# A graph layer whose first three row tiles are multiplied in fp32 as they land

### What is the reference?

```python
# x: 2048 x 256, adj: 2048 x 2048 of 0 and 1
attn_a = sigmoid(concat([adj @ x, x], 1) @ Wa.T + ba)        # attn_b the same with Wb, bb
h = x @ W_sa
scores = (h @ a_sa[0, :256])[:, None] + (h @ a_sa[0, 256:])[None, :]
e = where(adj != 0, exp(-leaky_relu(scores, 0.01)), 0)
x_a = (e / (sum(e, 1, keepdims=True) + 1e-5)) @ h
x_b = adj @ (x @ W_gcnb) + b_gcnb
out = layernorm(x + sigmoid(attn_a * x_a + attn_b * x_b))
```

### What does the change do?

Three things change in the opening. Chunk 0 (three tiles) is no longer split before its products: its two feature halves and w's two halves are four loads, and each tile is multiplied as fp32 data, two products a tile, as soon as a half is there. Chunk 1 has three tiles instead of four and chunk 2 five; chunk 1's maximum is now found on VectorE and its sum over partitions taken on TensorE between the fp32 products, while chunk 0's goes to GpSimd. Chunk 0's high and low halves are still made, for the small products alone, but late: after r_hi of tile 3 and r_lo of tile 4. The points at which the small work is done move (SMALL_AFTER 3 to 6, S6_AFTER 8 to 9, and others), and the warming products at the start are 8, not 11, with none between the sums.

```diff
-CUT = (0, 3, 7, 11, 16)
+CUT = (0, 3, 6, 11, 16)
-SMALL_AFTER = 3
-S6_AFTER = 8
-COLS_AFTER = 5
-EXPO_AFTER = 7
+SMALL_AFTER = 6
+S6_AFTER = 9
+COLS_AFTER = 6
+EXPO_AFTER = 8
-WARM = 11
-BRIDGE = (2, 4)
+WARM = 8
 # SyncE
-            for c in range(NC):
-                if c == 1:
-                    sp.dma_start(w_f[:], w_rhs).then_inc(w_loaded, 16)
+            for k in range(KT):
+                sp.dma_start(x_t[:, first_half(k)], xT[:, first_half(k)]).then_inc(x0_loaded[k], 16)
+                sp.dma_start(w_f[:, k, :], w_rhs[:, k, :]).then_inc(w_loaded[k], 16)
+            for c in range(1, NC):
                 sp.dma_start(x_t[:, cols(c)], xT[:, cols(c)]).then_inc(x_loaded[c], 16)
 # GpSimd
-            top_of_x(1)
+            top_of_x(0)
 # ScalarE
+            sum_of_x(0)
             act.wait_ge(scale_w_set, 1)
             for k in range(KT):
                 nc.scalar.activation(w_hi[:, k, :], w_f[:, k, :], ACT.Copy,
                                      scale=scale_w[:, 0:1]).then_inc(wh_done, 1)
-            sum_of_x(1)
-            x_high(1)
+            sum_of_x(2)
             sum_of_x(3)
             x_high(2)
-            act.wait_ge(v_done, 1)
-            nc.scalar.copy(w6[:, :, 4:6], ...).then_inc(v_copied, 1)
 ...
             for t in range(JT):
                 act.wait_ge(r_done, t + 1)
                 nc.scalar.activation(halves(r_hi, t), r_bank(t), ACT.Copy, scale=down(t)).then_inc(rh_done, 1)
                 if t == 1:
+                    act.wait_ge(v_done, 1)
+                    nc.scalar.copy(w6[:, :, 4:6], ...).then_inc(v_copied, 1)
+                if t == 2:
                     x_high(3)
+                if t == 3:
+                    x_high(0)
 # VectorE (the order; before: chunk 0's maximum, w's, both scales, x_hi of 0, w_low, x_low(0), ...)
+            for k in range(KT):
+                dve.wait_ge(w_loaded[k], 16)
+                nc.vector.tensor_reduce(peaks_w[:, k:k + 1], w_f[:, k, :], ...).then_inc(peak_w_done, 1)
             dve.wait_ge(top_w_done, 1)
+            nc.vector.reciprocal(scale_w[:, 0:1], sum_w).then_inc(scale_w_set, 1)
+            peak_of_x(1)
             w_low(0)
+            dve.wait_ge(top_x_done[1], 1)
+            nc.vector.reciprocal(scale_x[:, 1:2], sum_x).then_inc(scale_x_set[1], 1)
 ...
+            nc.vector.tensor_scalar(x_hi[:, cols(1)], x_t[:, cols(1)], scale_x[:, 1:2], None,
+                                    ALU.mult).then_inc(xh_done[1], 1)
             w_low(1)
             x_low(1)
             scale_of_x(2)
 ...
             x_low(2)
+            scale_of_x(3)
 ...   # after r_lo of tile t
-                if t == 0:
+                if t == 1:
                     small_peak()
-                if t == 1:
+                if t == 2:
                     small_split()
+                if t == 3:
                     x_low(3)
+                if t == 4:
+                    x_low(0)
 # TensorE
+            def raw_product(t, k):
+                ins = nc.tensor.matmul(r_banks[t][:], x_t[:, feats(k, t)], w_f[:, k, :], start=(k == 0),
+                                       stop=(k == KT - 1))
+                if k == KT - 1:
+                    ins.then_inc(r_done, 1)
+
+            for k in range(KT):
+                pe.wait_ge(x0_loaded[k], 16)
+                pe.wait_ge(w_loaded[k], 16)
+                for t in range(CUT[1]):
+                    raw_product(t, k)
+                    if k == 0 and t == 1:
+                        ...   # both halves' maxima of w summed over partitions, top_w_done
+                    if k == 1 and t == 0:
+                        ...   # chunk 1's maximum summed over partitions, top_x_done[1]
-                for t in range(CUT[1]):
+                for t in range(CUT[1], CUT[2]):
                     ins = x_product(t, i)
 ...
```

More of the change, by code:

```diff
@@ L93, in graph_layer @@
         peaks_x = sb("peaks_x", [P, NC], F32)
-        peaks_w = sb("peaks_w", [P, 2], F32)
+        peaks_w = sb("peaks_w", [P, KT + 1], F32)
         least = sb("least", [P, 1], F32)
@@ L97, in graph_layer @@
         top_w = sb("top_w", [P, 2], F32)
-        scale_x = sb("scale_x", [P, NC + 1], F32)
+        scale_x = sb("scale_x", [P, NC], F32)
         r_down = sb("r_down", [P, NC], F32)
@@ L159, in graph_layer @@
         v_loaded = sem("v_loaded")
-        w_loaded = sem("w_loaded")
+        w_loaded = [sem(f"w_loaded{k}") for k in range(KT)]
+        x0_loaded = [sem(f"x0_loaded{k}") for k in range(KT)]
         misc_loaded = sem("misc_loaded")
@@ L244, in cols, with first_half @@
             return slice(KT * CUT[c] * P, KT * CUT[c + 1] * P)
+        def first_half(k):
+            return slice(k * CUT[1] * P, (k + 1) * CUT[1] * P)
         def feats(k, t):
@@ L317, in top_of_x @@
             def top_of_x(c):
+                to = c if c else NC
                 pool.wait_ge(peak_x_done[c], 1)
-                nc.gpsimd.partition_all_reduce(top_x[:, c:c + 1], peaks_x[:, c:c + 1], P,
+                nc.gpsimd.partition_all_reduce(top_x[:, to:to + 1], peaks_x[:, c:c + 1], P,
                                                MAXABS).then_inc(top_x_done[c], 1)
-            top_of_x(1)
+            top_of_x(0)
             load_adj(0)
@@ L327, in _ @@
             pool.wait_ge(peak_6_done, 1)
-            nc.gpsimd.partition_all_reduce(top_w[:, 1:2], peaks_w[:, 1:2], P, ADD).then_inc(top_6_done, 1)
+            nc.gpsimd.partition_all_reduce(top_w[:, 1:2], peaks_w[:, KT:KT + 1], P, ADD).then_inc(top_6_done, 1)
             load_adj(2)
@@ L376, in sum_of_x @@
             def sum_of_x(c):
-                act.wait_ge(x_loaded[c], 16)
+                if c == 0:
+                    for k in range(KT):
+                        act.wait_ge(x0_loaded[k], 16)
+                else:
+                    act.wait_ge(x_loaded[c], 16)
                 nc.scalar.activation(x_lo[:, cols(c)], x_t[:, cols(c)], ACT.Abs,
                                      accum_out=peaks_x[:, c:c + 1]).then_inc(peak_x_done[c], 1)
+            sum_of_x(0)
             act.wait_ge(scale_w_set, 1)
@@ L384, in _ @@
                                      scale=scale_w[:, 0:1]).then_inc(wh_done, 1)
-            sum_of_x(1)
-            x_high(1)
+            sum_of_x(2)
             sum_of_x(3)
             x_high(2)
-            act.wait_ge(v_done, 1)
-            nc.scalar.copy(w6[:, :, 4:6], v_cols.rearrange("p (k c) -> p k c", k=KT)).then_inc(v_copied, 1)
-            act.wait_ge(r_down_set, 1)
+            act.wait_ge(r_down_set, 2)
             for t in range(JT):
@@ L396, in _ @@
                 if t == 1:
+                    act.wait_ge(v_done, 1)
+                    nc.scalar.copy(w6[:, :, 4:6], v_cols.rearrange("p (k c) -> p k c", k=KT)).then_inc(v_copied, 1)
+                if t == 2:
                     x_high(3)
+                if t == 3:
+                    x_high(0)
                 if t == COLS_AFTER + 1:
@@ L549, in scale_of_x @@
                 scale_of(scale_x[:, c:c + 1], top_x[:, c:c + 1]).then_inc(scale_x_set[c], 1)
-            def scale_of_sum(scale, top):
-                return nc.vector.reciprocal(scale, top)
             def w_low(k):
@@ L559, in w_low @@
                                                op1=ALU.subtract).then_inc(w_split, 1)
[L561 to L566, removed]
+            for k in range(KT):
+                dve.wait_ge(w_loaded[k], 16)
+                nc.vector.tensor_reduce(peaks_w[:, k:k + 1], w_f[:, k, :], AX.X, ALU.max,
+                                        apply_absolute_value=True).then_inc(peak_w_done, 1)
@@ L567, in _ @@
             dve.wait_ge(top_w_done, 1)
[L568 to L571, removed]
+            nc.vector.reciprocal(scale_w[:, 0:1], sum_w).then_inc(scale_w_set, 1)
+            peak_of_x(1)
             w_low(0)
-            w_low(1)
-            x_low(0)
@@ L575, in _ @@
[L575 to L579, removed]
+            dve.wait_ge(top_x_done[1], 1)
+            nc.vector.reciprocal(scale_x[:, 1:2], sum_x).then_inc(scale_x_set[1], 1)
+            nc.vector.tensor_scalar(top_x[:, 1:2], sum_x, XTOP, None, ALU.mult).then_inc(sums_kept, 1)
@@ L580, in _ @@
+            nc.vector.tensor_scalar(top_w[:, 0:1], sum_w, XTOP, None, ALU.mult).then_inc(sums_kept, 1)
+            dve.wait_ge(scale_x_set[1], 1)
+            nc.vector.tensor_scalar(x_hi[:, cols(1)], x_t[:, cols(1)], scale_x[:, 1:2], None,
+                                    ALU.mult).then_inc(xh_done[1], 1)
+            w_low(1)
             x_low(1)
             scale_of_x(2)
-            scale_of_x(3)
-            link(nc.vector.tensor_reduce(top_x[:, NC:NC + 1], top_x[:, 0:NC], AX.X, ALU.max))
@@ L584, in _ @@
-            link(scale_of(scale_x[:, NC:NC + 1], top_x[:, NC:NC + 1]))
-            nc.vector.tensor_scalar(r_down[:], top_x[:, 0:NC], scale_x[:, NC:NC + 1], RDOWN / XTOP, ALU.mult,
+            dve.wait_ge(sums_kept, 2)
+            dve.wait_ge(top_x_done[0], 1)
+            dve.wait_ge(top_x_done[3], 1)
```

(42 more changed lines are left out.)

### What did one profiled run look like?

One profiled execution on the slowest core, in us unless ns is written; L12 is line 12 of the kernel. 1 busy time (PEld: TensorE's weight loads), 2 busy tenths in 40 slices (PEclk: granted clock), 3 DMA queues, 4 the chain that ended last, 5 costly groups with the idle time before them and its releaser, 6 DMA issues.

```text
span 180.3 us, 4067 instructions
## 1 busy us (share of the span) xinstructions
PE 172.0 (95%) x1474; PEld 139.7 (77%) x1474; DVE 144.5 (80%) x307; ACT 118.2 (66%) x205; POOL 19.1 (11%) x32
## 2 busy tenths in 40 slices
PE   7999999999999999999999999999999999999950
PEld 2545564788888888888888888888888888888840
DVE  1799999599996743979978769799593979999783
ACT  2268737599955629489359793990996859727340
POOL 0041200212211200000130000004000000040111
PEclk9999999999999999999999999999999999999996
DMA  5969960699999986600003000000200000003001
GB/s 145 395 161 177 154 123 2 230 174 213 214 212 217 212 170 200 269 0 2 4 0 120 0 0 0 0 0 0 106 10 0 0 4 2 0 0 122 28 30 58
DMA packets 5646, 16.92 MB, mean 94 GB/s; under 512 B 1264, under 2 KB 2048, under 8 KB 5504
## 3 DMA queue, kind: packets, MB, share of 16 engines
q0 software_dynamic: 2304, 8.39, 24.5%
q1 hardware_dynamic: 3328, 8.34, 12.9%
HBM read 23.01 MB, written 2.11 MB: 139 GB/s over the span
## 4 chain that ended last, share of the span: by engine, by line
PE 89%; DVE 5%; issue 2%; ACT 2%; POOL 1%; POOLq 0%; DVEq 0%
PE gcn L928 15%; PE gcn L930 15%; PE att L944 15%; PE att L938 15%; PE att L940 15%; PE att L865 6%; PE gcn L865 3%; PE gcn L832 3%; ACT w_hi L383 1%; DVE x_parts L528 1%; DVE peaks_x L539 1%; ACT x_parts L378 1%; DVE x_t L697 1%; DVE stats L708 0%; DVE x_parts L704 0%
## 5 line engine op out<-in xcount | busy, mean ns | idle before, releaser
L938 PE MATMUL att<-r_hi,f_hi 128*128 128x257 f16 x256 | 61.6, 273 | 0.0
L940 PE MATMUL att<-r_lo,f_hi 128*128 128x256 f16 x256 | 61.5, 272 | 0.0
L928 PE MATMUL gcn<-r_hi,adj 128*128 128x258 f16 x256 | 60.0, 273 | 0.0
L930 PE MATMUL gcn<-r_lo,adj 128*128 128x258 f16 x256 | 59.8, 272 | 0.0
L502 DVE SCALAR_TENSOR_TENSOR f<-f,cap,adj 128x512 f32<-128x512 f32 x64 | 45.1, 747 | 18.2 <-ACT f L354 16.4
L944 PE MATMUL att<-r_hi,f_lo 128*128 128x257 f16 x256 | 44.9, 273 | 0.0
L354 ACT ACTIVATE f<-sl_wide,expo_b 128x512 f32<-128x512 f32 (+1 forms) x64 | 42.5, 714 | 1.1 <-DMA sl_wide<-sl_dram 1.1
L511 DVE TENSOR_TENSOR f_lo<-f,f_hi 128x1024 f16<-128x1024 f32 x32 | 39.0, 1221 | 3.2 <-ACT f_hi L361 2.5
L361 ACT CAST f_hi<-f 128x1024 f16<-128x1024 f32 x32 | 33.1, 1035 | 9.9 <-PE att L944 5.5
L944 PEld LDWEIGHTS att<-r_hi,f_lo 128*128 128x128 f16 x256 | 24.9, 97 | 3.5 <-DVE f_lo L511 0.3
L930 PEld LDWEIGHTS gcn<-r_lo,adj 128*128 128x128 f16 (+1 forms) x256 | 25.0, 98 | 3.3
(11 more groups left out here) (117 smaller groups left out, 143.3 us busy)
## 6 DMA issues: line engine op xcount, KB each, us to landing
adj<-in_adjT POOLq DMA_DIRECT2D x16, 512.0 KB, 6.9
x_r<-in_xrows SPq DMA_DIRECT2D x1, 2048.0 KB, 7.8
out_dram<-x_r SPq DMA_DIRECT2D x3, 512.0 KB, 2.7
x_t<-in_xT SPq DMA_DIRECT2D x2, 512.0 KB, 6.3
sl_wide<-sl_dram SPq DMA_DIRECT2D x1, 768.0 KB, 5.1
x_t<-in_xT SPq DMA_DIRECT2D x1, 640.0 KB, 7.8
w_f<-in_w SPq DMA_DIRECT2D x1, 512.0 KB, 4.9
out_dram<-x_r SPq DMA_DIRECT2D x4, 128.0 KB, 1.8
```

What stands on the lines that cost most here:

```text
L928: nc.tensor.matmul(gcn[it][:, 0:GC], a, r_hi[:, jt, G0:RC], start=(jt == 0), stop=False, skip_group_check=True)
L930: return nc.tensor.matmul(gcn[it][:, 0:GC], a, r_lo[:, jt, G0:RC], start=False, stop=(jt == JT - 1), skip_group_check=True)
L938: nc.tensor.matmul(att[it][:, 0:HC], f, r_hi[:, jt, 0:HC], start=(jt == 0), stop=False, skip_group_check=True)
L940: nc.tensor.matmul(att[it][:, 0:D], f, r_lo[:, jt, 0:D], start=False, stop=False, skip_group_check=True)
```

### What were the times without the change?

| | |
|---|---|
| median of 3 runs | 182.41 us |
| profiled execution | 182.42 us, span 180.3 us |
| TensorE (PE) | busy 172.0 us, 95% of the span |
| VectorE (DVE) | busy 144.5 us, 80% |
| ScalarE (ACT) | busy 118.2 us, 66% |
| chain that ended last | 89% TensorE, 5% VectorE, 2% issue, 2% ScalarE |

### What happened to the run time?

The edit cost 1.6% of the run time.

The changed kernel takes 185.42 us (median of 4 runs, 184.83 to 186.62), beside 182.72 us for the kernel before in the same series: a ratio of 1.0165, 95% interval 1.0117 to 1.0213. The profiled execution took 186.62 us, the longest of the four, with a span of 184.5 us (180.3 before). Its mean granted TensorE clock is 0.975, that of the other three 0.981 to 0.983 (before: 0.992), so what it shows of the clock is somewhat more than the median execution lost.

The account below looks back on a forecast made before the run. VectorE's list was taken to bound the opening: 8.2 us, 14.4 of work and 1.2 of waits start the small products at 23.8; the opening ends 0.4 us later, plus slow first fp32 products: 182.9 us, range 181.8 to 184.2.

Parts of the forecast that it names:

- no change: Whole kernel: a time within 0.5% of the kernel before, chance 0.50; slower by over 0.5% had 0.34, faster 0.16.
- TensorE has stood idle some 2 us behind tile 9: Opening, ahead of the small products: TensorE idle some 2 us after tile 9, before they start at 23.8 us.
- the sum: Opening: VectorE's work after w's scale plus waits starts the small products at 23.8 us; the opening ends 0.4 us later.
- the other side: Opening: early scales and hidden small VectorE operations start the small products at 22.3 us, time 181.3 us; over 0.5% faster, 0.16.
- VectorE's list: Opening, from w's scale ready at 8.2 us: maximum, low and high halves, five evictions and little scale operations, 14.4 us.
- 14.4 + 1.2: Opening: 14.4 us of VectorE work, plus 1.2 us waiting for chunk 1's sum, chunk 2's high half and copied small weights.
- 0.4: End of the opening: 23.8 - 22.13 - 1.29 = 0.4 us later, with some more from the slow first fp32 products.
- the estimate, 5.2: Opening on TensorE: the six added fp32 products cost 2.6 to 5.2 us, against 3.9 us of half-precision products removed.

### Why was the prediction wrong?

The prediction gave 182.9 us, range 181.8 to 184.2, and most weight to no change; the kernel got 1.65% slower.

- **The main cause.** In the changed kernel TensorE waits 2.76 us, between tile 9 and the small products, for the low half of chunk 0, which VectorE now makes last. Behind that idle time the granted clock is 0.50 until shortly before 32 us. With the wait left as it was and TensorE kept busy through it with products of zeros, the clock stayed at 1.00 and the kernel took 183.75 us instead of 185.42; with VectorE and ScalarE only reordered so that the wait was 0.46 us, it took 181.75 us, less than the 182.35 us of the kernel before beside it. Without any fp32 tile product, the kernel before with chunk 3's low half made late (TensorE idle 2.29 us) also went to 0.50 and took 186.23 us. So the idle time is the cause of the whole loss, and the clock that fell behind it makes up more than half of it, by these times about 1.8 us of 3.0 (1.65%).
- **The step that failed.** The prediction saw the wait ("TensorE has stood idle some 2 us behind tile 9") and counted it as a delay of that length and nothing more. That the clock would fall behind it was in neither the sum nor the other side, and the range ended at 184.2 us. In the profiled execution the clock took 2.56 us of the 4.19 us by which the opening ended later, where the sum had nothing. The Trainium skill, TensorE: Matmul & The Clock Gate, Part 1 (What's actually happening), says that a hardware monitor "sets K/N based on how busy the PE has been recently", K/N being the share of clock pulses let through; the trace agrees, with 1.00 ahead of the idle time and 0.50 behind it.
- **A term that was too small.** The prediction put the start of the small products at 23.8 us; it was 25.06. Of the 1.26 us, 0.59 stood ahead of VectorE's list (chunk 1's maximum started at 8.79 us, not 8.2: w's second half came so late that its maximum began at 7.54 us), 0.52 were in the list and its waits (8.79 to 24.91, 16.12 us instead of 14.4 + 1.2), and 0.15 lay between the low half and the first product. So the wait's own share was 1.63 us, not 0.4. The first part is not the same in each trace: with the same loads w's scale was read at 8.71 us here, at 8.41 in the kernel with products of zeros and at 8.30 in the reordered one.
- **What held.** That the start of the small products, less one tile, decides the end of the opening as long as the clock stays, and that five evictions (readings of a PSUM bank into r_lo) and a late low half set that start. With the clock held up by products of zeros, that start, less one tile, moved by 24.68 - 22.13 - 1.30 = 1.25 us and the end of the opening by 34.19 - 32.93 = 1.26; the loss was 183.75 - 182.35 = 1.4 us, and the time lies inside the predicted range. The six fp32 products took 5.4 us (three pairs of 1.80), a little over the upper bound of the estimate, 5.2.
- **The other side.** The prediction's way to 181.3 us, the fp32 products bringing the scales early, didn't come (w's scale was read at 8.71 us, 7.80 before); the kernel with another order reached 181.75 us by using time in which both engines waited.

What stays open: why w's second half landed late. Four loads stand where two stood, and the DMA packets went from 5646 to 5934; putting the two loads back alone wasn't tried. With the same four loads its maximum began at 7.54, 6.99 and 6.17 us in three kernels' traces, so one trace doesn't settle it. The reordered kernel's opening ended 1.07 us earlier than before the change and its span only 0.6 us (179.7 beside 180.3): TensorE waited for the exponentials' low half, and at the first product with it (40.09 us beside 40.85) 0.76 us were left. Where the rest went was not followed.

### What carries over to other kernels?

When a change leaves TensorE waiting for microseconds in the middle of dense work, price the wait twice: its length, and the slower products behind it, at up to twice their time until the clock is back (here 2.57 us a tile instead of 1.30). Look for the operand that is needed by all and made last, and move it into time in which its engine waits anyway; here that alone turned a loss of 1.65% into a gain of 0.5%. Where the wait can't be taken away, products whose result is thrown away can be worth their place; here they gave back about 1.8 us.

### What did the runs show of the hardware?

- Behind an idle time of 2.76 us in the changed kernel the granted clock was 0.50, and so it was behind one of 2.29 us in the traced execution of the kernel before with chunk 3's low half made late; another execution of that kernel, at 184.83 us with a mean clock of 0.995, seems not to have lost it, but no trace shows that. Behind 0.46 us in the reordered kernel it stayed at 1.00, and also behind 1.22 us early in the changed kernel:

```profile
8.29 0.38 PE L902 MATMUL gcn<-peaks_w,ones 128*128 128x1 f32 x2 [1.22 <-DVE peaks_w L573]
```

- The clock came back late. In the changed kernel TensorE worked without a gap from 25.06 us on, first at narrow products of 12 and 6 columns for 1.7 us, then at dense ones from 26.77, and the clock was still at 0.50 up to 31 us. There it fell at the end of the idle time (0.98 on average from 24.5 to 25.0 us, 0.50 from 25.0 to 25.5). In the kernel before with chunk 3's low half made late, the clock fell only after the idle time was over: the stretch 24 to 26 us, with the small products from 24.44, has 0.91 and the next 0.50.
- An fp32 product of 128x512 stands in the trace as two records, and takes 0.86 us at the full clock, four times the 0.216 us of an fp16 one; one that followed narrow products took 0.94 (10.47 to 11.41). The rows are the last two fp32 products of the changed kernel, the second ones of tiles 1 and 2, in TensorE's timeline:

```profile
10.47 1.11 PE L889 MATMUL att<-w_f,x_t 128*128 128x512 f32 x2
11.41 1.02 PE L889 MATMUL gcn<-w_f,x_t 128*128 128x512 f32 x2
```

The second product, from 11.41 us to the first fp16 one at 12.27, took 0.86 us. The Trainium skill, FP8 and Floating Point Precision, TensorE Precision Notes, says that true fp32 makes four passes through the array; the trace agrees with 0.86 beside 4 x 0.216.
